# Label loads on GpSimd's queue, one attention pace, and a second tile that joins at visit 36

**Profile.** One profiled execution on the slowest core, in us unless ns is written; L12 is line 12 of the kernel. 1 busy time (PEld: TensorE's weight loads), 2 busy tenths in 40 slices (PEclk: granted clock), 3 DMA queues, 4 the chain that ended last, 5 costly groups with the idle time before them and its releaser, 6 DMA issues.

```text
span 1102.4 us, 13371 instructions
## 1 busy us (share of the span) xinstructions
PE 923.1 (84%) x3698; PEld 684.4 (62%) x3698; DVE 716.3 (65%) x2686; ACT 583.9 (53%) x1607; POOL 295.9 (27%) x315
## 2 busy tenths in 40 slices
PE   1485989999999999689999999999998989983212
PEld 0254656777777777467777777777776666662212
DVE  4872997886966432159788633396874656769873
ACT  2633695667848323234444444454444677777543
POOL 7777747536440000000000000000000002324874
PEclk9687999999999999989999999999999999997555
DMA  8646988889755325899999965699899999998993
GB/s 260 220 116 170 362 291 296 301 302 331 238 180 170 121 99 165 331 361 421 414 416 385 388 257 166 207 404 364 322 348 344 414 412 408 413 392 351 424 428 143
DMA packets 95166, 334.36 MB, mean 303 GB/s; under 512 B 10746, under 2 KB 53124, under 8 KB 84852
## 3 DMA queue, kind: packets, MB, share of 16 engines
q1 hardware_dynamic: 84724, 302.45, 72.4%
q0 software_dynamic: 9600, 30.73, 9.0%
q10 hardware_dynamic: 768, 0.34, 0.1%
HBM read 332.53 MB, written 0.95 MB: 303 GB/s over the span
## 4 chain that ended last, share of the span: by engine, by line
PE 64%; DMA 16%; DVE 9%; POOL 5%; issue 3%; ACT 1%; SPq 1%; POOLq 0%; ACTq 0%; DVEq 0%
PE acc L1110 51%; PE xp L1068 8%; DMA raw<-in_w 8%; DMA stream<-in_lab 6%; POOL stream L650 4%; DVE room L695 3%; DVE stream L810 2%; DMA second<-h_rows 2%; PE xp L1089 1%; DVE cross L751 1%; DVE cross L754 1%; PE xp L1169 1%; SPq L540 1%; ACT raw L896 1%; PE acc L1125 0%
## 5 line engine op out<-in xcount | busy, mean ns | idle before, releaser
L1110 PE MATMUL acc<-raw,cross 128*128 128x300 f32 (+1 forms) x2840 | 742.2, 421 | 38.7 <-DVE cross L754 20.0
L1110 PEld LDWEIGHTS acc<-raw,cross 128*128 128x128 f32 (+1 forms) x2840 | 541.0, 192 | 226.4 <-DVE cross L754 27.3
L896 ACT ACTIVATE raw<-raw,g 128x300 f32<-128x300 f32 (+1 forms) x882 | 400.1, 532 | 285.5 <-DMA raw<-in_w 280.7
L751 DVE TENSOR_TENSOR cross<-first,second 128x640 f32<-128x640 f32 (+1 forms) x276 | 216.5, 804 | 192.3 <-PE acc L1110 105.9
L661 POOL TENSOR_TENSOR stream<-stream,o 128x300 f32<-128x300 f32 x66 | 57.9, 907 | 654.5 <-DMA stream<-in_lab 649.3
L650 POOL DMA_INDIRECT stream<-in_pair,idx x200 | 202.9, 1014 | 113.7 <-issue 59.4
L810 DVE CUSTOM_DVE_ANT_0 stream<-stream,xp 128x300 f32<-128x300 f32 x494 | 195.0, 462 | 10.1 <-DMA stream<-in_lab 9.8
L695 DVE SCALAR_TENSOR_TENSOR room<-stream,wsc 128x300 f32<-128x300 f32 x400 | 165.9, 472 | 14.8 <-DMA stream<-in_pair,idx 14.8
L1068 PE MATMUL xp<-stream,early 128*128 128x301 f32 x400 | 110.1, 426 | 10.5 <-DVE early L727 10.5
L842 ACT ACTIVATE xp<-stream 128x300 f32<-128x300 f32 x200 | 84.2, 421 | 42.4 <-DMA stream<-in_pair,idx 37.3
L1068 PEld LDWEIGHTS xp<-stream,early 128*128 128x128 f32 x400 | 77.6, 195 | 38.1 <-DVE early L727 12.1
(11 more groups left out here) (84 smaller groups left out, 303.9 us busy)
## 6 DMA issues: line engine op xcount, KB each, us to landing
raw<-in_w SPq DMA_DIRECT2D x194, 750.0 KB, 7.1
stream<-in_lab SPq DMA_DIRECT2D x56, 1500.0 KB, 11.3
early<-in_lab SPq DMA_DIRECT2D x9, 1500.0 KB, 12.6
spare<-in_lab SPq DMA_DIRECT2D x9, 1500.0 KB, 14.2
second<-h_rows SPq DMA_DIRECT2D x44, 256.0 KB
second<-h_rows SPq DMA_DIRECT2D x50, 128.0 KB
raw<-in_lab SPq DMA_DIRECT2D x4, 1500.0 KB, 27.4
stream<-in_pair,idx POOLq DMA_INDIRECT x200, 4.8
```

What stands on the lines that cost most here:

```text
L751: ins = dve.tensor_tensor(cross[:, x % CR, 0:n, :], first[:, t, DG * s:DG * s + n, :], other.unsqueeze(1).broadcast_to([P, n, P]), ALU.mult)
L896: act.activation(tile, tile, ACT.Copy, scale=g[0:rows_of(u, k), DG * u + k:DG * u + k + 1])\
L1110: ins = pe.matmul(acc[:, t, 0:E], cross[0:rows, x % CR, k, :], raw[0:rows, v % RAWS, k * E:(k + 1) * E], start=False, stop=x == DONE[t] an ...
```

**Timings so far.**

- median of three runs: 1108.24 us
- profiled execution, its own time: 1104.44 us
- its span: 1102.4 us
- PE (TensorE) busy: 923.1 us (84%)
- DVE (VectorE) busy: 716.3 us (65%)
- ACT (ScalarE) busy: 583.9 us (53%)
- POOL (GpSimd) busy: 295.9 us (27%)
- read from device memory: 332.53 MB, 303 GB/s over the span

**Task.**

```python
q1 = attn_pool(x, mask, w1, b1, w2)      # softmax over the 50 rows, then weighted sum
q2 = attn_pool(x, mask, w3, b3, w4)
h = concatenate([q1, q2], 1) @ w5 + b5   # (512, 300)
f6 = h @ w6 + b6
iu, ju = triu_indices(300, k=1)          # 44850 pairs
g = (v @ v.T)[iu, ju]
cross = h[:, iu] * h[:, ju] * g          # (512, 44850)
f7 = cross @ w7 + b7                     # w7 is (44850, 300)
out8 = concatenate([f6, f7], 1) @ w8 + b8
z = einsum("bu,bku->bk", out8, label_embedding)   # labels (512, 200, 300)
y = relu(relu([z, dense] @ W1 + b1) @ W2 + b2) @ W3
```

**Modification.** GpSimd issues the labels of the stages with products and the small factor loads (`last_load`), in an order of its own, each as soon as its buffer is free. SyncE keeps the weights, the other factors and the last labels, which have semaphores of their own. The attention takes 9 products for each batch throughout, and the weighted sums of a group lie in three batches of the next instead of four. `JOIN` falls from 44 to 36 and `ALONE` from 48 to 40: the second tile shares visits with the first from unit 36 on, and the fourth with the third from unit 40 on.

```diff
@@ -54,7 +54,7 @@
 
 
 
-JOIN, ALONE = 44, 48
+JOIN, ALONE = 36, 40
 
 
 def alone(t):
@@ -160,16 +160,13 @@
 
 def label_slot(c):
 
-    if c < MORE:
-        return c % SBUFS, c // SBUFS + 1
-    n, turn = (c - MORE) % TBUFS, (c - MORE) // TBUFS + 1
-    return n, turn + (MORE // SBUFS if n < SBUFS else 0)
+    return c % SBUFS if c < MORE else (c - MORE) % TBUFS
 
 
 def chunk_before(c):
 
-    mine = label_slot(c)[0]
-    earlier = [n for n in range(c) if label_slot(n)[0] == mine]
+    mine = label_slot(c)
+    earlier = [n for n in range(c) if label_slot(n) == mine]
     return earlier[-1] if earlier else None
 
 
@@ -219,7 +216,7 @@
     m = 0
     for j in range(AHEAD, GROUPS):
         for b in range(NB):
-            size = 9 if j < 2 * AHEAD else 13
+            size = 9
             for n in range(GN):
                 vector(place(m + n * size // GN), "score", j, b * GN + n)
             half, m = m + size // 2, m + size
@@ -231,12 +228,11 @@
                 continue
             if b == 0:
                 maximum(end, j - 1)
-            if b == 1:
-                weighed(end, j - 1, 0)
-            if b in (2, 3):
-                weighed(place(half), j - 1, 2 * b - 3)
-                weighed(end, j - 1, 2 * b - 2)
-            if b == 4:
+            if b in (1, 2):
+                weighed(place(half), j - 1, 2 * b - 2)
+                weighed(end, j - 1, 2 * b - 1)
+            if b == 3:
+                weighed(place(half), j - 1, NB - 1)
                 divided(end, j - 1)
     j = GROUPS - 1
     x = place(m)
@@ -278,6 +274,15 @@
 
 place_labels()
 LABEL_X = {c: x for x, c in LABELS_AT.items()}
+
+RELAYED = len(LABEL_X) + SBUFS
+
+
+def label_turn(c):
+
+    return sum(label_slot(n) == label_slot(c) for n in range(0 if c < RELAYED else RELAYED, c + 1))
+
+
 
 CHAIN, TOWER = {}, {}
 for t in range(BT - 1):
@@ -398,6 +403,7 @@
         s_last = sem("last_second_factors_loaded")
         s_sc = sem("w7_scaled")
         s_lab = [sem(f"labels_loaded_{n}") for n in range(TBUFS)]
+        s_rest = [sem(f"last_labels_loaded_{n}") for n in range(TBUFS)]
         s_out = sem("out_written")
 
         s_ident = sem("ident_ready")
@@ -450,7 +456,7 @@
 
         def labels(c):
 
-            n = label_slot(c)[0]
+            n = label_slot(c)
             size = LK * E
             if n < 6:
                 return sflat[:, n * size:(n + 1) * size]
@@ -462,6 +468,19 @@
                 return rflat[:, (n - 8) * size:(n - 7) * size]
             return flat1[:, 0:size]
 
+        def label_sem(c):
+
+            return (s_lab if c < RELAYED else s_rest)[label_slot(c)]
+
+        def label_load(engine, c):
+
+            before = chunk_before(c)
+            if before is not None:
+                engine.wait_ge(s_lu, before + 1)
+                if shared(before + 1):
+                    engine.wait_ge(s_la, shared(before + 1))
+            engine.dma_start(labels(c), a["lab"][c]).then_inc(label_sem(c), 16)
+
         def batch(j, b):
 
             q = NB * j + b
@@ -471,6 +490,10 @@
             return (FP * j + n) % SLOTS
 
         TOPS = 7
+
+        def h_rows_from(row, t, *dims):
+
+            return bass.AP(h_rows.tensor, row * B + t * P, [[step * B, n] for step, n in dims] + [[1, P]])
 
         def last_buffers(n, kind):
 
@@ -498,10 +521,6 @@
                 if v >= RAWS:
                     sp.wait_ge(s_cf, ENDS[v - RAWS])
                 sp.dma_start(raw[:, v % RAWS, :], a["w7"][VISITS[v][0]]).then_inc(s_raw[v % RAWS], 16)
-
-            def h_rows_from(row, t, *dims):
-
-                return bass.AP(h_rows.tensor, row * B + t * P, [[step * B, n] for step, n in dims] + [[1, P]])
 
             def second_load(f):
 
@@ -526,19 +545,6 @@
                     sp.dma_start(second[0:RIM * ARC, f % SR, 1, 0:P],
                                  h_rows_from(EDGE, lo, (1, RIM), (0, ARC))).then_inc(s_se[f % SR], 16)
 
-            def last_load(t):
-
-                for n in range(len(LAST)):
-                    for kind in range(2):
-                        to, rows, ks = last_buffers(n, kind)
-                        for m, k in enumerate(ks):
-                            step = LAST[n][k][1]
-                            if kind == 0:
-                                src = h_rows_from(LAST_ROW[n] + step, t, (1, RUN), (0, DG))
-                            else:
-                                src = h_rows_from(EDGE + step, t, (1, RIM), (1, ARC))
-                            sp.dma_start(to[:, m, :], src).then_inc(s_last, 16)
-
             for v in range(RAWS):
                 w7_load(v)
 
@@ -558,16 +564,6 @@
                 for at, count in ((0, PERIOD), (PERIOD, PERIOD), (2 * PERIOD, 36), (2 * PERIOD + 36, 2)):
                     sp.dma_start(first[at:at + count, t, 2 * DG:3 * DG, :],
                                  h_rows_from(LEFT + at % PERIOD, t, (1, count), (1, DG))).then_inc(s_fi[t][2], 16)
-
-            def label_load(c):
-
-                n = label_slot(c)[0]
-                before = chunk_before(c)
-                if before is not None:
-                    sp.wait_ge(s_lu, before + 1)
-                    if shared(before + 1):
-                        sp.wait_ge(s_la, shared(before + 1))
-                sp.dma_start(labels(c), a["lab"][c]).then_inc(s_lab[n], 16)
 
             h_out(0)
 
@@ -582,7 +578,7 @@
                 second_load(f)
             first_left(0)
 
-            sent, filled = 0, SR
+            filled = SR
             for v in range(RAWS, len(VISITS)):
                 if FILL_OF[v] == (filled, 0):
                     second_load(filled)
@@ -591,26 +587,14 @@
 
                 now, earlier = ENDS[v - RAWS], ENDS[v - RAWS - 1] if v > RAWS else 0
                 for t in range(1, BT):
-                    if earlier < later(H_AT[t], 8) <= now:
+                    if earlier < later(H_AT[t], 5) <= now:
                         h_out(t)
-                    if earlier < later(H_AT[t], 12) <= now:
+                    if earlier < later(H_AT[t], 10) <= now:
                         sp.wait_ge(s_hp[t], 16)
                         sp.wait_ge(s_hw[t], 32)
                         first_plain(t, 0)
                         first_plain(t, 1)
                         first_left(t)
-                    if earlier < later(DONE[t - 1], 1) <= now:
-
-                        sp.wait_ge(s_cr, DONE[t - 1] + 1)
-                        last_load(t)
-                if earlier < later(H_AT[BT - 1], 16) <= now:
-
-                    sp.wait_ge(s_ws, NB * GROUPS)
-                    sp.wait_ge(s_hx, BT)
-                    last_load(0)
-                if now >= later(H_AT[BT - 1], 16) and sent < SBUFS:
-                    label_load(sent)
-                    sent += 1
                 if earlier < later(DONE[1], 1) <= now:
                     sp.wait_ge(s_cr, DONE[1] + 1)
                     sp.dma_start(wt1, a["wt1"][0:K, :].rearrange("(c p) n -> p c n", p=KZ)).then_inc(s_top, 16)
@@ -620,17 +604,13 @@
                     sp.dma_start(wt3[:, :], a["wt3"]).then_inc(s_top, 16)
                     sp.dma_start(bt1[:, :], a["bt1"]).then_inc(s_top, 16)
                     sp.dma_start(bt2[:, :], a["bt2"]).then_inc(s_top, 16)
-                while sent >= SBUFS and sent - SBUFS in LABEL_X and sent < MORE + SBUFS \
-                        and later(LABEL_X[sent - SBUFS], 8) <= now:
-                    label_load(sent)
-                    sent += 1
-            for c in range(sent, CHUNKS):
-                if label_slot(c) == (SBUFS, 1):
+            for c in range(RELAYED, CHUNKS):
+                if label_slot(c) == SBUFS and label_turn(c) == 1:
 
                     sp.wait_ge(s_cf, len(TILES))
-                if label_slot(c) == (TBUFS - 1, 1):
+                if label_slot(c) == TBUFS - 1 and label_turn(c) == 1:
                     sp.wait_ge(s_cr, len(TILES))
-                label_load(c)
+                label_load(sp, c)
             sp.wait_ge(s_out, 16 * BT)
 
         @engines.gpsimd
@@ -651,11 +631,40 @@
                                             bass.IndirectOffsetOnAxis(idx[:, j * FP + n:j * FP + n + 1], 0))\
                         .then_inc(s_gat[s], 16)
 
+            def last_load(t):
+
+                if t:
+
+                    pool.wait_ge(s_cr, DONE[t - 1] + 1)
+                pool.wait_ge(s_hp[t], 16)
+                pool.wait_ge(s_hw[t], 32)
+                for n in range(len(LAST)):
+                    for kind in range(2):
+                        to, rows, ks = last_buffers(n, kind)
+                        for m, k in enumerate(ks):
+                            step = LAST[n][k][1]
+                            if kind == 0:
+                                src = h_rows_from(LAST_ROW[n] + step, t, (1, RUN), (0, DG))
+                            else:
+                                src = h_rows_from(EDGE + step, t, (1, RIM), (1, ARC))
+                            pool.dma_start(to[:, m, :], src).then_inc(s_last, 16)
+
+
```

(17 more changed lines are left out.)

**Predicted.** The prediction took transfers to bound the kernel after visit 71 or so. From 1108 us it took 14 for fewer bytes and 10 for better filled transfers, adding no TensorE gain: 1084 us, range 1060 to 1104.

**After the run.** The edit cost 4.5% of the run time.

The changed kernel took 1158.53 us (median; 1156.28 to 1161.37) against 1108.28 us of the kernel before, measured beside it: a ratio of 1.0453, interval 1.0424 to 1.0483. It is 50 us slower, on the other side of the forecast and outside its range.

The account below looks back on a forecast made before the run.

Parts of the forecast that it names:

- Transfers set the end, so the time follows the bytes: After visit 71 or so transfers bound the kernel; it ends when the bytes are through, plus about 15 us.
- The jam of labels and weights: Eight label loads stand before weights in one queue; removing this frees about 13 us of TensorE, not added.
- 10 us net from better filled transfers: Earlier first labels and a smaller gap between two tiles' labels fill the DMA engines better, 10 us net.
- 14 for the bytes: Eight fewer weight visits, 194 to 186, save 6.1 MB, about 14 us of transfer at 426 GB/s.
- The way to the slower side: Faster attention pace starves TensorE and labels take bandwidth from single-tile weight visits: about 1118 us; slower given 0.10.

**Why the prediction was wrong.**

The kernel was forecast at 1084 us, and it became 50 us slower, at 1158.53 us, because the new issue order and the new pace brought three waits in the middle and at the end of the products. The move of the issues to GpSimd is the larger part: with it as the only change the kernel took 1146.54 us, some 37 us more than before, and it brought the first and the third wait of this table. The second came with the new order of the attention. Measured by taking each wait alone out of the changed kernel (1158.53 us):

| wait | taken out by | time |
|---|---|---|
| VectorE's crossed feature held 20.00 us behind 28 label products of GpSimd | those products started after all crossed features | 1139.74 us |
| the denominator taken right behind a group's last weights | taken nine products later | 1140.2 us |
| eight label loads issued within 6 us, weights stuck behind them | the first two together, then one load per about 7.6 us or more | 1146.72 us |

The first two taken out together gave 1119.14 us, and all three gave 1102.95 us, 0.9947 of the kernel before. So the three waits account for the whole loss of 50 us and hid a gain of about 6. No one of them is the cause alone. Taken out singly they gave back 18.8, 18.3 and 11.8 us; the third gave 16.2 us once the other two were gone.

- **"Transfers set the end, so the time follows the bytes": this step failed.** The bytes fell as said, from 332.53 to 326.38 MB. But the engines for transfers were not kept full: from 1040 to 1060 us they moved nothing, because all label buffers were full and those that empty them stood still: VectorE was held in a crossed feature, and ScalarE, whose sums released the next load, waited for the last accumulator. A saturated close (427 GB/s in the kernel before) says what sets the close, and not that the work before it may slip for nothing. In the changed kernel the close was about as long as before (102 us from the last accumulator's read to the end of the span, against 106) and began 60 us later (that read came at 1056.3 instead of 996.4 us).
- **The jam of labels and weights, some 13 us of TensorE's time, is removed: the opposite happened.** In the kernel before, SyncE put one label load between two weight loads, so its order paced the labels; TensorE's longest idle time there was 10.88 us, behind ScalarE, which had itself waited up to 14.11 us for weights. On GpSimd's queue all eight came within 6 us; four small loads of SyncE took 27.33 us to issue (2.30 before), and TensorE waited 20.1 us for weights. With the issue on GpSimd as the only change, that wait was 28.1 us. Pacing the eight loads brought it to 7.0 us in the changed kernel.
- **10 us net from better filled transfers: not seen in the changed kernel.** The gap between two tiles' labels was filled (a share of 0.92 instead of 0.52 from 650 to 700 us), but the share fell elsewhere. With all three waits taken out, saved bytes and fuller transfers, less whatever loss was left, came to 6 us, where the forecast had booked 24 (14 for the bytes, 10 for the filling).
- **The way to the slower side named the right symptom, a starved TensorE in the attention, and mis-sized it.** It was priced, with labels taking bandwidth from weights (which came true as the wait of 20.1 us), at 1118 us. VectorE was busy for only 37.64 of 50 us while TensorE idled, and most of the idling came from the place of the denominator. VectorE builds crossed tiles up to five ahead; a denominator right behind the last weights makes it wait (7.45 us in one group) until TensorE has eaten that stock, and TensorE then waits for it (3.67 us). The length of VectorE's wait is not the cost: in the kernel before, where the read stood thirteen products behind the last weights, VectorE waited 5.80 us for it, and TensorE was busy for 50.00 of 50 us. Taking the denominator nine products later raised TensorE from 46.26 to 47.20 of 50 us (from 194 to 209 product records) from 200 to 250 us, brought the granted clock there from 0.93 to 1.00, and saved 18.3 us. What is left to 50 of 50 (221 records), which the old pace gave, goes with the faster pace or with what is left of that wait; no run parted the two. It is the smaller part: moving the denominator brought the end of the first tile 17.5 us forward, and with all three waits taken out that end came at 498.9 us, by estimate 8 us later than the kernel before (470.6 us) with 20 us for the 40 more products.
- **What the forecast did not look at: GpSimd runs its program in order too.** Its label products stand behind its last label load, which waits for VectorE. They began at 1028 instead of 921 us, 28 back to back, and kept a crossed feature of two operands in SBUF waiting for 20.00 us and TensorE for 17.91. With those products started a moment later, the same operation took at most 0.559 us. The Trainium skill (SBUF — State Buffer, section "Who interferes with whom") says that a VectorE instruction with two SBUF inputs contends with a GpSimd instruction that reads SBUF. The trace agrees: VectorE's label products, which take one operand from PSUM, ran at 0.39 us a step beside a busy GpSimd as without it, while the crossed feature with both operands in SBUF took 20.00 us and ended 0.42 us after GpSimd's run.

**What to carry to other kernels.**

Moving issues to an idle engine moves everything behind them in that engine's program, and takes away the pacing that the old order gave: look at what will stand behind the new waits, and meter bulk loads against the small ones that feed the bottleneck. A producer that runs ahead should not wait for its consumer's newest result; put such a read a batch later, so that stock is left when it returns. A queue of GpSimd products with SBUF operands is kept away from VectorE operations on which TensorE waits.

**What was not expected of the hardware.**

A VectorE operation waited not for one GpSimd operation (about 0.8 us) but for the whole run of 28. It did so in every kernel in which that operation met the long run: 20.00 us in the changed kernel, 19.77 us with the new issue as the only change, 20.56 us with only the label loads paced. In the kernel before, a run of three held a pair of crossed tiles for only 2.62 instead of 1.55 us, and itself took 3.54 us, where three such products alone took 2.38 us; so there VectorE got in between and both lost. Why it did not get in between in the long run is open; no run here tells it.

Of two queues that shared the transfer engines, the one with 12.3 MB of label loads kept a queue of small loads and weights back for some 27 us while the engines moved 417 GB/s (430 to 455 us); the separate queue gave no priority to the loads that mattered.
